# Per-engine semaphore clearing with earlier loads, and attention score weights formed after two tiles, in a macaron layer on eight cores

## The chip, the cores and the metric

The kernel runs on all 8 cores of one Trainium2 chip. Each core works on two of the 16 sequences and there is no traffic between cores. The metric is the device time of the slowest core in microseconds (us).

## The reference

With x of shape [16, 4096, 1024], 16 heads and a feed-forward width of 64 with 16 inner units for each channel:

```
x = x + 0.5 * ffn(layernorm(x));  x = x + attn(layernorm(x));  x = x + 0.5 * ffn(layernorm(x))
ffn(x):  s = x @ Win + bin;  h = relu(s[..., None] * W1 + b1);  g = sum_h(h * W2) + b2;  out = g @ Wout + bout
attn(x): q = x @ Wq + bq;  k = x @ Wk + bk
         q_w = softmax over tokens((q @ Wqa + bqa) / 8);  pooled_q = per head sum of q_w * q
         qk = k * pooled_q;  k_w = softmax over tokens((qk @ Wka + bka) / 8);  pooled_k = per head sum of k_w * qk
         out = (pooled_k * q) @ Wt + bt + q
```

## The kernel before

A core takes its two sequences one after the other (`si` 0 and 1). A sequence is 8 tiles of 512 tokens (`NT`, index `t`), a tile is 4 blocks of 128 tokens. Every sequence has three stages. In `phase_a` each tile is projected, runs through the first feed-forward part and gets its second layer norm's statistics and its query scores; `phase_b` does the two softmaxes over all tokens and makes one combined weight `m_s`; `phase_c` multiplies all tiles by it, adds the second feed-forward part and stores. The five engine programs (`sync_program`, `gpsimd_program`, `tensor_program`, `vector_program`, `scalar_program`) are written out by hand, each runs in its own order, and they meet at semaphores, `S[name]`. SP and POOL issue the DMAs; the others are PE, DVE and ACT.

**The opening.** POOL clears all 139 semaphores (L234 to L235) and then raises `go` (L236), for which every other engine waits. SP issues eleven loads (L205 to L215), first `wqf_s`, the transposed query weight in float32, 4 MB. POOL issues four small loads (L247 to L250: `wqab_s`, `wxt_s` from woutT_l, `wx_s` twice) and then the tiles of the first sequence, `xload`, L243. These cast float32 to bfloat16, as does everything on POOL's queue whose target is bfloat16. After tile 2 POOL waits for `v_wqc` and loads `wtT_l` (L255).

DVE's program begins with constants (L599 to L653) in which it waits for one load after another (L607 `ld_cols`, L612 `ld_woutT`, L615 `ld_eye`, and so on to `ld_rows1`). It then writes the centred feed-forward input weight `wa_s[:, :, 0:64]` (L658, `v_win`). ACT sums the eight parts of `wqf_s` (L1032, `s_wm`), DVE subtracts the mean and writes bfloat16 (L668, `v_wqc`). From that PE forms the **score weights**: the product of Wqa and the centred Wq (L294), the bias (L298), its transpose (L303), and the products of the result with Wout and with the columns (L310 to L317). DVE copies these out: L675, L677 into `wa_s[:, :, 66:82]`, L681 and L682 into `wx_s` (`v_wg`). Only after them does PE start `phase_a`.

**Stage A, first sequence.** The first sequence has no transposed load. PE transposes each tile (`turn`, L345; it needs `ld_xN` and `eyeb_s`) into two PSUM banks, blocks 0 and 2 through the one, which ACT copies (L1068), blocks 1 and 3 through the other, which DVE copies (L707). The projection (L379) multiplies a tile by `wa_s`, 82 columns: 64 feed-forward inputs, a row sum, a bout column, 16 scores. DVE copies the results (L732, L734), ACT's sums of squares (L1040) give the layer norm (L742, L1045, L1048), DVE writes `st_s` (L769). One tile later come `ffn_in` (L327), 16 inner units on DVE (L691) and their sum on PE (`ffn_sum`, L335), two tiles later the update of xN_s (L403, L782). The order on PE in step `k` is:

```python
project(k); ffn_in(k - 1); turn(k + 1); wg1(k - 2); ffn_sum(k - 1); x1(k - 2)
```

(short names for L379, L327, L345, L392, L335, L403). At `k == 3` follows `y0` (L407 to L415): PE waits for `wtT_l` and for DVE's updates, 64 matmuls (L411), a copy by DVE (L796). POOL's wkT_l load (L258) follows the last tile, wq_l (L260) waits for `v_y0`.

Of the kernel before, what the change touches and what calls it, by code (L numbers as in the profile page):

```python
# [15 lines left out]
D = 1024  # L16
# [23 lines left out]
def build_in(nseq, stk):  # L40
# [31 lines left out]
    def sbt(name, shape, dt=F32):  # L72
# [71 lines left out]
             "p_xt", "s_xt", "v_xt", "ld_wq", "ld_wk", "ld_wkT", "ld_wt", "ld_wqc", "d_wqc",  # L144
# [14 lines left out]
    go = stk.enter_context(nc.semaphore("sem_go"))  # L159

# [42 lines left out]
    def sync_program(e):  # L203
        e.wait_ge(go, 1)
        e.dma_start(out=wqf_s, in_=wqT_l).then_inc(S["ld_wqf"], 16)  # L205
        e.dma_start(out=winf_s, in_=win_l).then_inc(S["ld_win"], 16)
        e.dma_start(out=eyef_s[:], in_=eye_l).then_inc(S["ld_eye"], 16)
        e.dma_start(out=self_s[:], in_=sel_l).then_inc(S["ld_sel"], 16)
        e.dma_start(out=cols_s[:], in_=cols_l).then_inc(S["ld_cols"], 16)
        e.dma_start(out=inner_s[:], in_=inner_l).then_inc(S["ld_inner"], 16)  # L210
        e.dma_start(out=chan_s[:], in_=chan_l).then_inc(S["ld_chan"], 16)
# [3 lines left out]
        e.dma_start(out=setrow_s[:, D:2 * D], in_=rows_l[1:2, :]).then_inc(S["ld_rows1"], 16)  # L215
        e.wait_ge(S["v_wqc"], NCH)
# [16 lines left out]
    def gpsimd_program(e):  # L233
        for s in list(S.values()) + [go]:  # L234
            e.sem_clear(s)  # L235
        e.sem_inc(go, 1)  # L236
# [9 lines left out]

        e.dma_start(out=wqab_s[:], in_=wqa_l).then_inc(S["ld_wqa"], 16)  # L247
# [33 lines left out]
    def tensor_program(e):  # L281
        e.wait_ge(go, 1)
# [5 lines left out]
        mm.then_inc(S["p_mean"], 1)  # L288

        e.wait_ge(S["v_wqab"], 1)  # L290
        e.wait_ge(S["v_wqc"], NCH)
        for v in range(2):
            for c in range(NCH):
                mm = e.matmul(pb[2 + v][0:H, :], wqab_s[:, c, :], m_s[:, c, half(v)],  # L294
                              start=(c == 0), stop=(c == NCH - 1))
        e.wait_ge(S["v_const"], 1)
        for c in range(NCH):
            mm = e.matmul(pb[1][0:H, 0:1], wqab_s[:, c, :], colb_s[:, 0, c:c + 1],  # L298
                          start=(c == 0), stop=(c == NCH - 1))
        mm.then_inc(S["p_weff"], 1)  # L300
        e.wait_ge(S["v_weffx"], 2)
        for c in range(NCH):
            mm = e.matmul(pb[6][:, c * H:(c + 1) * H], pxc_s[0:H, blk(c)], eyeb_s[0:H, 0:H],  # L303
                          start=True, stop=True)
        mm.then_inc(S["p_wefft"], 1)
        e.wait_ge(S["v_weff"], 1)
        e.wait_ge(S["v_win"], 1)
        e.wait_ge(S["ld_woutT"], 16)
        for c in range(NCH):
            mm = e.matmul(pb[4][0:65, 0:NA], wxt_s[:, c, :], wa_s[:, c, :],  # L310
                          start=(c == 0), stop=(c == NCH - 1))
        e.matmul(pb[5][96:97, 0:NX], colb_s[:, 2, 0:1], wa_s[:, 0, 0:NX], start=True, stop=False)
        for c in range(NCH):
            e.matmul(pb[5][96:97, 65:66], colb_s[:, 3, c:c + 1], wa_s[:, c, 65:66],
                     start=False, stop=False, skip_group_check=True)
        for c in range(1, NCH):
            mm = e.matmul(pb[5][96:97, 0:NX], colb_s[:, 2, c:c + 1], wa_s[:, c, 0:NX],  # L317
                          start=False, stop=(c == NCH - 1))
        mm.then_inc(S["p_wg"], 1)
        e.wait_ge(S["v_wg"], 2)  # L320
        e.wait_ge(S["ld_row64"], 16)
# [27 lines left out]
        def phase_a(si):  # L349
# [5 lines left out]
            for k in range(NT + 4):  # L355
# [11 lines left out]
                if k < NT:  # L367
# [38 lines left out]
                if si == 0 and k == 3:  # L406
# [190 lines left out]
    def vector_program(e):  # L597
        e.wait_ge(go, 1)
# [58 lines left out]
        for c in range(NCH):  # L657
# [13 lines left out]
        e.wait_ge(S["p_weff"], 1)
        e.wait_ge(S["v_wmz"], 6)
        e.tensor_add(hc_s[:, 0:1], pb[1][0:H, 0:1], hb_s[:, 0:1])
        for v in range(2):
            e.tensor_copy(out=pxc_s[0:H, half(v)], in_=pb[2 + v][0:H, :]).then_inc(S["v_weffx"], 1)  # L675
# [557 lines left out]
```

## Time and profile before

| | |
|---|---|
| median of 3 runs | 1010.5 us (1009.74 to 1011.83) |
| profiled execution, its own time | 1008.25 us |
| its span (slowest core, core 7) | 1006.7 us; the other cores 1002.8 to 1006.5 us |
| busy: PE / DVE / ACT / POOL | 735.5 / 558.6 / 340.0 / 29.3 us |
| share of the last-ending chain | PE 59%, DVE 17%, issue 10%, ACT 8%, DMA 3% |
| mean granted TensorE clock, all cores | 0.799 to 0.805 |

A span runs from the first to the last instruction of one core; all times of rows are us from its start. The chain is followed back from the last instruction, at each step to what released it. The page's slices are 25.2 us each: PE is at 0, 3, 6 and 7 tenths in the first four, while DMA is at 5, 9, 9 and 9.

### The profile page before, as it was taken

The numbers are of one execution on the slowest core, as the hardware profiler recorded it, in microseconds if no ns is written. First come the engines' busy times: TensorE is split into PE (matmuls) and PEld (weight loads), VectorE is DVE, ScalarE is ACT, GpSimd is POOL, SyncE is SP. The second block draws the span as 40 slices with busy tenths as digits, with TensorE's granted clock in tenths as the row PEclk, the third lists the DMA queues.
The fourth block names the chain that finished last, engine by engine and source line by source line (L and its number), as shares of the span: only waits on it lengthen the run. The fifth ranks groups of instructions, "written<-read, shape, count | busy, mean of one in ns | idle before, by whom it ended". The sixth has DMA issues, their size and how long they took to land.

```text
span 1006.7 us, 16412 instructions; the slowest of 8 cores (1002.8 to 1006.7 us)
## 1 busy us (share of the span) xinstructions
PE 735.5 (73%) x5198; PEld 361.9 (36%) x5198; DVE 558.6 (55%) x1531; ACT 340.0 (34%) x675; POOL 29.3 (3%) x41
## 2 busy tenths in 40 slices
PE   0367777645459999999985778655449999999995
PEld 0154534213324444444432333213324444444441
DVE  3527577742242256666665687763242246666666
ACT  0458687430001122222223788550001123222221
POOL 1000000000000000000000100000000000000000
PEclk9977776655569999999995555556568999999996
DMA  5999780004300414888899990000700001222224
GB/s 166 173 181 169 124 141 1 1 1 79 90 1 1 64 22 106 172 172 167 173 181 213 160 165 2 1 0 15 154 1 1 1 2 63 98 91 85 85 84 167
DMA packets 37447, 89.88 MB, mean 89 GB/s; under 512 B 3506, under 2 KB 11954, under 8 KB 36724
## 3 DMA queue, kind: packets, MB, share of 16 engines
q0 software_dynamic: 25632, 44.34, 30.8%
q1 hardware_dynamic: 11732, 44.50, 11.9%
q8 instruction: 45, 0.74, 0.3%
q14 instruction: 38, 0.31, 0.1%
HBM read 97.51 MB, written 35.65 MB: 132 GB/s over the span
## 4 chain that ended last, share of the span: by engine, by line
PE 59%; DVE 17%; issue 10%; ACT 8%; DMA 3%; DVEq 1%; POOLq 1%; ACTq 0%; POOL 0%; SPq 0%
PE pb L548 22%; PE pb L335 8%; PE pb L513 6%; DVE xN_s L782 6%; ACT junk_s L1040 5%; PE pb L564 3%; PE pb L555 3%; PE pb L403 3%; DVE hbuf_s L691 2%; PE pb L433 2%; DMA wxt_s<-woutT_l 2%; PE pb L551 2%; PE pb L491 1%; PE pb L458 1%; DVE r_s L989 1%
## 5 line engine op out<-in xcount | busy, mean ns | idle before, releaser
L1040 ACT ACTIVATE junk_s<-xN_s 128x1024 bf16<-128x1024 bf16 x192 | 202.9, 1057 | 256.0 <-DVE xN_s L935 218.9
L548 PE MATMUL pb<-m_s,xT_s 128*128 128x512 bf16 x1024 | 257.7, 380 | 1.2 <-DVE mg_s L925 1.2
L935 DVE SCALAR_TENSOR_TENSOR xN_s<-pb,stat_r,xN_s 128x512 bf16<-128x512 f32 x128 | 96.0, 750 | 134.8 <-PE pb L555 134.8
L335 PE MATMUL pb<-hbuf_s,w2d_s 128*128 128x256 bf16 x512 | 118.0, 315 | 34.8 <-DVE hbuf_s L691 34.7
L691 DVE TENSOR_SCALAR hbuf_s<-sT_s,inner_s,nb_s 128x256 bf16<-128x256 bf16 x512 | 136.5, 346 | 8.4 <-ACT sT_s L1055 8.4
L548 PEld LDWEIGHTS pb<-m_s,xT_s 128*128 128x128 bf16 x1024 | 95.8, 97 | 121.0 <-issue 13.3
L551 PE MATMUL pb<-m_s,xT_s 128*128 128x66 bf16 x512 | 99.0, 193 | 0.0
L782 DVE TENSOR_TENSOR xN_s<-pb,xN_s 128x512 bf16<-128x512 f32 x128 | 83.4, 687 | 13.8 <-PE pb L403 10.5
L335 PEld LDWEIGHTS pb<-hbuf_s,w2d_s 128*128 128x128 bf16 x512 | 50.0, 100 | 104.8 <-issue 93.6
L403 PE MATMUL pb<-wx_s,gte_s 65*128 65x512 bf16 x128 | 66.5, 543 | 25.8 <-DVE xN_s L782 24.8
L989 DVE TENSOR_TENSOR r_s<-pb,xN_s 128x512 f32<-128x512 f32 x128 | 81.5, 680 | 6.6 <-PE pb L564 5.1
L513 PE MATMUL pb<-r_s 128*128 128x512 bf16 (+1 forms) x384 | 64.4, 331 | 14.0 <-DVE r_s L914 14.0
L551 PEld LDWEIGHTS pb<-m_s,xT_s 128*128 128x128 bf16 x512 | 49.4, 96 | 7.9 <-issue 0.3
L555 PE MATMUL pb<-mg_s,gte_s 97*128 97x512 bf16 x128 | 48.7, 380 | 0.0
L513 PEld LDWEIGHTS pb<-r_s 128*128 128x128 bf16 x384 | 29.8, 100 | 48.5 <-issue 20.8
L1116 ACT ACTIVATE m_s<-pb 128x512 bf16<-128x512 f32 (+1 forms) x24 | 11.4, 473 | 104.1 <-PE pb L513 104.1
L564 PE MATMUL pb<-wx_s,go_s 64*128 64x512 bf16 x128 | 42.8, 424 | 3.2 <-ACT go_s L1062 2.6
L920 DVE CAST m_s<-pb 128x512 bf16<-128x512 f32 (+1 forms) x24 | 12.9, 536 | 52.9 <-PE pb L513 52.9
L379 PE MATMUL pb<-wa_s,xT_s 128*128 128x82 bf16 x512 | 35.5, 260 | 9.1 <-DVE st_s L769 4.2
L403 PEld LDWEIGHTS pb<-wx_s,gte_s 65*128 65x128 bf16 x128 | 13.2, 105 | 72.5 <-issue 71.5
L1110 ACT ACTIVATE xs_s<-xs_s 128x512 f32<-128x512 f32 x4 | 2.5, 636 | 103.7 <-DVE xs_s L821 103.7
L379 PEld LDWEIGHTS pb<-wa_s,xT_s 128*128 128x128 bf16 x512 | 32.9, 137 | 12.9 <-issue 12.9
(179 smaller groups left out, 667.2 us busy)
## 6 DMA issues: line engine op xcount, KB each, us to landing
out<-r_s SPq DMA_DIRECT2D x64, 512.0 KB, 3.3
xN_s<-xN POOLq DMA_DIRECT2D x16, 1024.0 KB, 23.6
xT_s<-xT POOLq DMA_DIRECT2D x8, 1024.0 KB, 16.6
r_s<-wqT_l SPq DMA_DIRECT2D x1, 4096.0 KB, 16.6
r_s<-wkT_l POOLq DMA_DIRECT2D x2, 2048.0 KB, 29.4
r_s<-wq_l POOLq DMA_DIRECT2D x2, 2048.0 KB, 16.6
m_s<-wk_l POOLq DMA_DIRECT2D x2, 2048.0 KB, 15.9
r_s<-wt_l POOLq DMA_DIRECT2D x2, 2048.0 KB, 24.3
```

The source lines that it names most:

```text
L335: e.matmul(pb[7][:, 0:256], w2d_s[:, h, :], h_s[:, (FI * f + h) % NHS, :], start=(h == 0), stop=(h == FI - 1)).then_inc(S["p_dg"], 1)
L403: e.matmul(pb[u % 2][:], gte_s[0:65, blk(4 * t + u // 2)], wx_s[0:65, half(u % 2)], start=True, stop=True).then_inc(S["p_x1"], 1)
L513: mm = e.matmul(pb[u % 4][:, 0:cs.stop - cs.start], r2_s[:, j, blk(c)], r1_s[:, j, cs], start=(j == 0), stop=(j == NCH - 1))
L548: e.matmul(out[:], xT_s[:, k, c, blk(b)], m_s[:, c, half(v)], start=(c == 0), stop=False)
L551: e.matmul(ext, xT_s[:, k, c, blk(b)], m_s[:, c, D:ME], start=(c == 0), stop=False)
L555: e.matmul(out[:], gte_s[:, blk(4 * k + b)], mg_s[:, half(v)], start=False, stop=True).then_inc(S["p_mm"], 1)
L564: e.matmul(pb[2 * (i % 2) + v][:], go_s[:, blk(b)], wx_s[0:64, half(v)], start=True, stop=True).then_inc(S["p_o"], 1)
L691: e.tensor_scalar(out=h_s[:, n % NHS, :], in0=sT_s[:, f % 2, :], scalar1=inner_s[:, 0, h:h + 1], scalar2=nb1_s[:, h:h + 1], op0=ALU.mult, ...
L782: e.tensor_tensor(out=xN_s[:, b, half(u % 2)], in0=pb[u % 2][:], in1=xN_s[:, b, half(u % 2)], op=ALU.add).then_inc(S["v_x1"], 1)
L935: e.scalar_tensor_tensor(out=xN_s[:, nb, half(v)], in0=pb[pair + v][:], scalar=stats["r1"][:, nb:nb + 1], in1=xN_s[:, nb, half(v)], op0=AL ...
L989: e.tensor_tensor(out=ob_s[:, slot, half(v)], in0=pb[pair + v][:], in1=xN_s[:, nb, half(v)], op=ALU.add).then_inc(S["v_x3"], 1)
L1040: e.activation(out=junk_s[:], in_=xN_s[:, nb, :], func=AF.Square, bias=0.0, scale=1.0, accum_out=stats[key][:, nb:nb + 1]).then_inc(S["s_s ...
```

## The change

- Semaphores are no longer all cleared by POOL. SP clears the 11 of its own loads, issues five (`win_l`, `cols_l`, then `wqT_l`, `eye_l`, `inner_l`), clears 58 others and raises `go`; POOL clears 12, issues tile 0 and its four small loads, clears 58 others and raises `go`. The others wait for `go` to be 2.
- Tiles 1 to 7 are issued next, before the wait for `v_wqc`; `wtT_l` comes after all of them, and `y0` moves from `k == 3` to `k == 6`.
- PE starts `phase_a` right after the mean of Win. Tiles 0 and 1 are projected with 66 columns, without the scores. DVE centres Wq (`centred`) at the end of step 0. The score weights come at the end of step 1 on PE and DVE, and after them 64 matmuls of 16 columns give the scores of tiles 0 and 1 from `xT_s`.

```diff
+    sync_first = ["ld_win", "ld_cols", "ld_wqf", "ld_eye", "ld_inner", "ld_chan", "ld_sel", "ld_hb",
+                  "ld_wka", "ld_rows0", "ld_rows1"]
+    pool_first = ["ld_xN%d" % t for t in range(NT)] + ["ld_wqa", "ld_woutT", "ld_wout", "ld_row64"]
+    others = [n for n in names if n not in sync_first and n not in pool_first]
+    early = 2
...
     def sync_program(e):
-        e.wait_ge(go, 1)
+        for n in sync_first:
+            e.sem_clear(S[n])
+        e.dma_start(out=winf_s, in_=win_l).then_inc(S["ld_win"], 16)
+        e.dma_start(out=cols_s[:], in_=cols_l).then_inc(S["ld_cols"], 16)
         e.dma_start(out=wqf_s, in_=wqT_l).then_inc(S["ld_wqf"], 16)
...
+        e.dma_start(out=inner_s[:], in_=inner_l).then_inc(S["ld_inner"], 16)
+        for n in others[0::2]:
+            e.sem_clear(S[n])
+        e.sem_inc(go, 1)
+        e.dma_start(out=chan_s[:], in_=chan_l).then_inc(S["ld_chan"], 16)
...
     def gpsimd_program(e):
-        for s in list(S.values()) + [go]:
-            e.sem_clear(s)
-        e.sem_inc(go, 1)
+        for n in pool_first:
+            e.sem_clear(S[n])
...
+        xload(0, 0)
         e.dma_start(out=wqab_s[:], in_=wqa_l).then_inc(S["ld_wqa"], 16)
         e.dma_start(out=wxt_s[:, :, 0:FM], in_=woutT_l).then_inc(S["ld_woutT"], 16)
...
-        for t in range(NT):
+        for n in others[1::2]:
+            e.sem_clear(S[n])
+        e.sem_inc(go, 1)
+        e.wait_ge(go, 2)
+        for t in range(1, NT):
             xload(0, t)
-            if t == 2:
-                e.wait_ge(S["v_wqc"], NCH)
-                e.dma_start(out=r1_s[:, :, 0:D], in_=wtT_l).then_inc(S["ld_wtT"], 16)
+        e.wait_ge(S["v_wqc"], NCH)
+        e.dma_start(out=r1_s[:, :, 0:D], in_=wtT_l).then_inc(S["ld_wtT"], 16)
...
     def tensor_program(e):
...
+            for b in range(4 * early):
+                for c in range(NCH):
+                    mm = e.matmul(pb[5][:, b * H:(b + 1) * H], xT_s[:, b // 4, c, blk(b % 4)],
+                                  wa_s[:, c, NX:NA], start=(c == 0), stop=(c == NCH - 1))
+            mm.then_inc(S["p_late"], 1)
+            e.wait_ge(S["v_wg"], 2)
+            e.wait_ge(S["v_weff"], 2)
+            e.wait_ge(S["ld_row64"], 16)
...
+            if t == 0:
+                e.wait_ge(S["v_wmz"], 2)
...
+                    ncol = NX if si == 0 and k < early else NA
+                    if q == 0:
+                        e.wait_ge(S["v_win"], 1)
...
-                if si == 0 and k == 3:
+                if si == 0 and k == early - 1:
+                    score_weights()
+                if si == 0 and k == 6:
                     e.wait_ge(S["ld_wtT"], 16)
...
     def vector_program(e):
...
+            e.wait_ge(S["p_late"], 1)
+            e.tensor_copy(out=xs_s[:, 0:4 * early, 2:NS],
+                          in_=pb[5][:, 0:4 * early * H].rearrange("p (b h) -> p b h", h=H)
+                          ).then_inc(S["v_weff"], 1)
...
-                if si == 0 and k == 3:
+                if si == 0 and k == 0:
+                    centred()
+                if si == 0 and k == early - 1:
+                    score_weights()
+                if si == 0 and k == 6:
                     e.wait_ge(S["p_y0"], 1)
```

The order of the instructions shows where the parts went. First PE, in the kernel before, from its first matmul to the first projection (names are `out<-in`, then the output's shape and the count):

```order
L286 MATMUL pb<-hbuf_s,onesf_s 128x64 x8
L294 MATMUL pb<-m_s,wqab_s 16x512 x16
L298 MATMUL pb<-colb_s,wqab_s 16x1 x8
L303 MATMUL pb<-eyeb_s,hbuf_s 128x16 x8
L310 MATMUL pb<-wa_s,wxt_s 65x82 x8
L312 MATMUL pb<-wa_s,colb_s 1x66
L314 MATMUL pb<-wa_s,colb_s 1x1 x8
L317 MATMUL pb<-wa_s,colb_s 1x66 x7
L345 MATMUL pb<-eyeb_s,xN_s 128x128 x32
L379 MATMUL pb<-wa_s,xT_s 128x82 x32
```

And PE in the changed kernel, from the projection of tile 1 to that of tile 2:

```order
L408 MATMUL pb<-wa_s,xT_s 128x66 x32
L351 MATMUL pb<-eyeb_s,st_s 128x128 x2
L371 MATMUL pb<-eyeb_s,xN_s 128x128 x32
L359 MATMUL pb<-hbuf_s,w2d_s 128x256 x16
L311 MATMUL pb<-m_s,wqab_s 16x512 x16
L315 MATMUL pb<-colb_s,wqab_s 16x1 x8
L320 MATMUL pb<-eyeb_s,hbuf_s 128x16 x8
L326 MATMUL pb<-wa_s,wxt_s 65x82 x8
...
L340 MATMUL pb<-wa_s,xT_s 128x16 x64
L408 MATMUL pb<-wa_s,xT_s 128x82 x32
```

The score weights' matmuls have gone from ahead of the first transposes to behind tile 0's `ffn_sum`, with 64 new ones behind them and ahead of tile 2's projection.

DVE at the end of its constants, before:

```order
L658 SCALAR_TENSOR_TENSOR wa_s<-pb,hbuf_s 128x64 x8
L664 TENSOR_SCALAR wmean_s<-wmean_s 128x8
L668 TENSOR_SCALAR m_s<-r_s,wmean_s 128x1024 x8
L673 TENSOR_TENSOR hc_s<-pb,hb_s 16x1
L675 CAST hbuf_s<-pb 16x512 x2
L677 CAST wa_s<-pb 128x8x16
L681 CAST wx_s<-pb 65x82
L682 CAST wx_s<-pb 1x66
L707 COPY xT_s<-pb 128x8x128 x2
```

and now:

```order
L690 SCALAR_TENSOR_TENSOR wa_s<-pb,hbuf_s 128x64 x8
L749 COPY xT_s<-pb 128x8x128 x2
L775 COPY xs_s<-pb 128x4x2
L777 CAST xwin_s<-pb 128x256
L780 TENSOR_TENSOR stat_t<-xs_s 128x4
L785 SCALAR_TENSOR_TENSOR stat_t<-stat_t,stat_ss 128x4
L749 COPY xT_s<-pb 128x8x128 x2
L813 TENSOR_TENSOR st_s<-pb,stat_r 128x2x2x64
L697 TENSOR_SCALAR wmean_s<-wmean_s 128x8
L701 TENSOR_SCALAR m_s<-r_s,wmean_s 128x1024 x8
```

The centring of Wq (m_s) now stands behind tile 0's step instead of ahead of the first copy of a transposed block.

## Rows read from the trace of the kernel before

**Rows 1.** Chain of waits, first 250 us: start us, us, what

```profile
13.02 18.93 DMA wxt_s<-woutT_l
...
40.30 5.40 DVE m_s L668 x8
45.84 6.39 PE pb L294 x16
...
57.59 1.03 PE pb L345 x8
...
115.03 3.69 PE pb L411 x64
```

**Rows 2.** Line L235, POOL's clears

```profile
L235 POOLq EVENT_SEMAPHORE_RANGE_CLEAR  x139: 44/44/48, 1.5 to 11.6; - x139
```

**Rows 3.** Timeline of SP: start us, us, engine line op tiles

```profile
11.81 0.39 SPq L205 DMA_DIRECT2D r_s<-wqT_l  x1
...
13.76 0.61 SPq L209 DMA_DIRECT2D cols_s<-cols_l  x1
```

**Rows 4.** Timeline of POOL

```profile
12.33 0.69 POOL L247 DMA_DIRECT2D wqab_s<-wqa_l  x1 [11.63 <-issue]
...
14.93 0.83 POOL L243 DMA_DIRECT2D xN_s<-xN  x1
32.28 1.51 POOL L243 DMA_DIRECT2D xN_s<-xN  x2 [16.52 <-issue]
```

**Rows 5.** DMA issues of the first 130 us: KB each, us to landing

```profile
r_s<-wqT_l SPq DMA_DIRECT2D x1, 4096.0 KB, 16.6
...
wxt_s<-woutT_l POOLq DMA_DIRECT2D x1, 128.0 KB, 18.9
```

**Rows 6.** DMA issues from 14.5 to 16 us: the first tile

```profile
xN_s<-xN POOLq DMA_DIRECT2D x1, 1024.0 KB, 23.7
```

**Rows 7.** DMA queues from 17 to 25 us: packets, MB, share

```profile
q1 hardware_dynamic: 74, 2.42, 99.0%
q0 software_dynamic: 74, 0.02, 2.5%
```

**Rows 8.** DMA queue from 31.95 to 38.7 us

```profile
q0 software_dynamic: 555, 1.10, 106.7%
```

**Rows 9.** Timeline of DVE

```profile
18.69 3.47 DVE L606 MEMSET gte_s<- 1x4096 bf16 x1 [0.98 <-DVE wa_s L604]
...
32.04 0.19 DVE L613 TENSOR_SCALAR wxt_s<-cols_s 128x8 bf16<-128x8 f32 x1 [0.74 <-DMA wxt_s<-woutT_l]
...
61.84 0.69 DVE L707 COPY xT_s<-pb 128x1024 bf16<-128x1024 bf16 x1 [1.58 <-PE pb L345]
...
74.93 0.16 DVE L742 SCALAR_TENSOR_TENSOR stat_t<-stat_t,stat_ss 128x4 f32<-128x4 f32 x1 [1.15 <-ACT junk_s L1040]
```

**Rows 10.** Timeline of ACT

```profile
39.37 0.19 ACT L1032 ACTIVATION_READ_ACCUMULATOR junk_s<-r_s 128x1 f32 x1
...
66.67 1.00 ACT L1068 ACTIVATE xT_s<-pb 128x1024 bf16<-128x1024 bf16 x1
```

**Rows 11.** Timeline of PE

```profile
56.08 0.54 PE L317 MATMUL pb<-wa_s,colb_s 128*1 128x66 bf16 x7
...
62.78 1.39 PE L379 MATMUL pb<-wa_s,xT_s 128*128 128x82 bf16 x32 [1.05 <-DVE xT_s L707]
...
70.69 2.35 PE L379 MATMUL pb<-wa_s,xT_s 128*128 128x82 bf16 x32 [1.67 <-DVE st_s L769]
...
82.83 1.39 PE L379 MATMUL pb<-wa_s,xT_s 128*128 128x82 bf16 x32 [0.17 <-issue]
```

**Rows 12.** Windows of line L548: length, PE busy, PEld busy, clock, DMA

```profile
420.00:440.00 20.00, 15.29 (x62) 5.72 (x62) 1.00 0.97 173
```

**Rows 13.** Windows of line L491, the same columns

```profile
249.20:252.50 3.30, 3.24 (x104) 3.16 (x104) 0.50 0.99 281
```

**Rows 14.** Chain of waits from 242 to 265 us

```profile
252.45 4.12 issue
...
260.13 2.64 issue
```

More of the change, by code:

```diff
@@ L288, in tensor_program, with score_weights @@
         mm.then_inc(S["p_mean"], 1)
-        e.wait_ge(S["v_wqab"], 1)
-        e.wait_ge(S["v_wqc"], NCH)
-        for v in range(2):
+        def score_weights():
+            e.wait_ge(S["v_wqab"], 1)
+            e.wait_ge(S["v_wqc"], NCH)
+            e.wait_ge(S["v_win"], 1)
+            for v in range(2):
+                for c in range(NCH):
+                    mm = e.matmul(pb[v][0:H, :], wqab_s[:, c, :], m_s[:, c, half(v)],
+                                  start=(c == 0), stop=(c == NCH - 1))
+            e.wait_ge(S["v_const"], 1)
@@ L293, in tensor_program @@
             for c in range(NCH):
-                mm = e.matmul(pb[2 + v][0:H, :], wqab_s[:, c, :], m_s[:, c, half(v)],
+                mm = e.matmul(pb[5][0:H, 0:1], wqab_s[:, c, :], colb_s[:, 0, c:c + 1],
                               start=(c == 0), stop=(c == NCH - 1))
[L296 to L300, printed above, removed]
@@ L320, in tensor_program @@
-        e.wait_ge(S["v_wg"], 2)
-        e.wait_ge(S["ld_row64"], 16)
+            mm.then_inc(S["p_weff"], 1)
+            e.wait_ge(S["v_weffx"], 2)
+            for c in range(NCH):
+                mm = e.matmul(pb[5][:, c * H:(c + 1) * H], pxc_s[0:H, blk(c)], eyeb_s[0:H, 0:H],
+                              start=True, stop=True)
+            mm.then_inc(S["p_wefft"], 1)
+            e.wait_ge(S["v_weff"], 1)
+            e.wait_ge(S["ld_woutT"], 16)
+            for c in range(NCH):
+                mm = e.matmul(pb[0][0:65, 0:NA], wxt_s[:, c, :], wa_s[:, c, :],
+                              start=(c == 0), stop=(c == NCH - 1))
@@ new lines, in score_weights @@
+            e.matmul(pb[1][96:97, 0:NX], colb_s[:, 2, 0:1], wa_s[:, 0, 0:NX], start=True,
+                     stop=False)
+            for c in range(NCH):
+                e.matmul(pb[1][96:97, 65:66], colb_s[:, 3, c:c + 1], wa_s[:, c, 65:66],
+                         start=False, stop=False, skip_group_check=True)
+            for c in range(1, NCH):
+                mm = e.matmul(pb[1][96:97, 0:NX], colb_s[:, 2, c:c + 1], wa_s[:, c, 0:NX],
+                              start=False, stop=(c == NCH - 1))
@@ L671, in vector_program @@
[L671 to L675, printed above, removed]
-        e.wait_ge(S["p_wefft"], 1)
-        e.tensor_copy(out=wa_s[:, :, NX:NA],
-                      in_=pb[6][:, 0:NCH * H].rearrange("p (c h) -> p c h", h=H)).then_inc(
-            S["v_weff"], 1)
-        e.wait_ge(S["p_wg"], 1)
@@ L681, in vector_program, with centred @@
[L681 to L682 removed]
+        def centred():
+            e.wait_ge(S["s_wm"], NCH)
+            e.tensor_scalar(out=wmean_s[:, 1, :], in0=wmean_s[:, 0, :], scalar1=-1.0 / D,
+                            scalar2=None, op0=ALU.mult).then_inc(S["v_wm"], 1)
+            e.wait_ge(S["v_wm"], 1)
+            for c in range(NCH):
+                e.tensor_scalar(out=m_s[:, c, 0:D], in0=wqf_s[:, c, :],
+                                scalar1=wmean_s[:, 1, c:c + 1], scalar2=None,
+                                op0=ALU.add).then_inc(S["v_wqc"], 1)
@@ new lines, in score_weights @@
+        def score_weights():
+            e.wait_ge(S["p_weff"], 1)
+            e.wait_ge(S["v_wmz"], 6)
+            e.tensor_add(hc_s[:, 0:1], pb[5][0:H, 0:1], hb_s[:, 0:1])
+            e.wait_ge(S["p_dg"], FI * (early - 1))
+            for v in range(2):
+                e.tensor_copy(out=pxc_s[0:H, half(v)], in_=pb[v][0:H, :]).then_inc(
+                    S["v_weffx"], 1)
+            e.wait_ge(S["p_wefft"], 1)
+            e.tensor_copy(out=wa_s[:, :, NX:NA],
+                          in_=pb[5][:, 0:NCH * H].rearrange("p (c h) -> p c h", h=H)).then_inc(
+                S["v_weff"], 1)
+            e.wait_ge(S["p_wg"], 1)
+            e.tensor_copy(out=wx_s[0:65, D:D + NA], in_=pb[0][0:65, 0:NA]).then_inc(S["v_wg"], 1)
+            e.tensor_copy(out=wx_s[96:97, D:D + NX], in_=pb[1][96:97, 0:NX]).then_inc(
+                S["v_wg"], 1)
+            e.wait_ge(S["p_late"], 1)
+            e.tensor_copy(out=xs_s[:, 0:4 * early, 2:NS],
+                          in_=pb[5][:, 0:4 * early * H].rearrange("p (b h) -> p b h", h=H)
+                          ).then_inc(S["v_weff"], 1)
```

56 lines of the change are left out of this document (15 added, 41 removed).

## The prediction

> **What bounds the kernel now.** I read the chain of waits over the first 250 us first, because everything that the change moves lies there. It shows one line of work with hardly a gap: POOL's clears, the load of woutT, DVE's constants, the centring of Wq, the score weights on PE, and only at 57.59 us the first transposes [rows 1]. The clears end at 11.6 us, 139 of them in 10.1 us, 0.073 us each [rows 2]. The two loads that decide next are issued behind them: wqT_l at 11.81 us [rows 3], landed 16.6 us later at 28.4, and woutT_l at 13.02 us [rows 1], landed 18.9 us later at 31.9 [rows 5]. DVE takes up its constants at 32.04 us [rows 9], which was waiting for woutT. Tile 0 has been in SBUF since 38.6 us (14.93 + 23.7) [rows 4, 6], 19 us before PE touches it. So PE's start is late because of the order of the programs and not because of tile 0. From there on the timelines of PE, DVE and ACT give the times of tiles 0 to 2, up to the projection of tile 2 at 82.83 us [rows 11]. At that point the two kernels meet again: behind it both do the same work in the same order, apart from y0. So the sum is the shift of that instruction.
>
> **Start of the loads.** SP clears 11 semaphores (0.8 us from 1.5) and issues two loads first, at about 0.49 us each (four issues lie between 11.81 and 13.76 [rows 3]). wqT_l is issued at 3.3 us, 8.5 earlier. POOL clears 12 (0.9 us), so tile 0 is issued at 2.4 us, 12.5 earlier. Its five issues take 3.4 us, as from 12.33 to 15.76 [rows 4], and 58 clears 4.2 us, so `go` is 2 at 10.0 us; SP is there by 9.0. DVE begins 1.7 us earlier, and its memsets end at 20.5 instead of 22.2 [rows 9]. SP's own clears are not in the trace; I take POOL's 0.073 us for them. If they were twice as slow, wqT_l would come 0.8 us later and `go` 2.4 us.
>
> **When the loads land.** Now tile 0 competes with wqT. Between 17 and 25 us the two queues moved 74 packets each, one for one, wqT's of 32 KB and small ones of POOL's queue [rows 7]. POOL's queue alone moved 555 packets in 6.75 us, 0.0122 us each, so tile 0's 512 take 6.2 us [rows 8]. wqT has 128 packets; about 90 of tile 0's pass between them, 1.1 us, and wqT lands at 3.3 + 16.6 + 1.2 = 21.1 us. The other 420 need 5.1 us and some 0.9 for SP's small loads between them: tile 0 lands at 27.1. woutT_l, now behind it on the same queue, landed 3.5 us behind wqT before and lands 3.5 behind tile 0 now: 30.6 us. That is only 1.3 us earlier than before. From below, tile 0 costs it nothing: 19.9 + 3.5 = 23.4. From above, the queue needs as long behind wqT as it did for tile 0 with all that was ahead (38.6 - 28.4 = 10.2): 31.3. I take 30.6, nearest to the measured rate.
>
> **DVE's constants and tile 0.** From woutT's landing to the centring DVE needed 8.0 us (32.04 to about 40.0 [rows 1, 9]); it ends at 38.6 now, and then copies transposed blocks at once. Block 1 takes 0.7 us, then PE transposes block 3, 1.0 and 0.3 of handshakes, and from DVE's last copy to the projection it was 0.94 us (61.84 to 62.78 [rows 9, 11]). The projection of tile 0 starts at 41.5 us, 21.3 earlier. ACT does not hold it: its sums end 11.1 us after wqT's landing (39.56 - 28.4 [rows 10]), at 32.2; it then waits for DVE's constants until about 35 and has copied blocks 0 and 2 by 38.5. The squares of tile 0 take 4.8 us (61.84 to 66.67 [rows 9, 10]), to 43.3.
>
> **Tile 1.** ACT starts the first copy of tile 1 when PE has projected tile 0 and transposed, at about 44.0. Before, the projection of tile 1 came 4.0 us after that copy's start (66.67 to 70.69 [rows 10, 11]), so now at 48.0, 22.7 us earlier. The centring now stands behind this on DVE, 5.7 us (5.40 and 0.3 for the mean): DVE comes to tile 1's results at 53.5 and to its L742 at 54.6. What waits for DVE there is tile 2's block 3 and the inner units of tile 0; ACT's squares of tile 1 are done by then, for which DVE idled before [rows 9]. From L742 to PE's projection of tile 2 it was 7.9 us (74.93 to 82.83); with ACT and PE ahead I take 7.4. Tile 0's sum on PE ends at 62.0, **20.8 us earlier**. Of the gain so far 1.9 us are lost to the centring.
>
> **The score weights, now on the path.** Sixteen matmuls of 512 columns took 6.39 us [rows 1]. In a stretch granted the full clock, 62 of that width took 15.29 us, 0.247 each [rows 12], which makes 4.0 us. PE has just done the inner sums and not been idle for 13 us; I take 5.0. The Trainium skill (TensorE: Matmul & The Clock Gate, Back-to-back issue gap) states 426.7 ns at 1.2 GHz and 215.7 ns at 2.4 GHz for this width; by the page the sixteen would be an estimated 6.8 or 3.5 us. The row of the cold case agrees within 7%, the other is slower by 15%. Then from 52.2 (45.84 + 6.39) to 56.6 [rows 1, 11] the bias, two copies, the transpose and the products: 4.4 us, unchanged. New are 64 matmuls of 16 columns; of that form 104 took 3.24 us even at a clock of 0.50 [rows 13], so 2.0 us, at most 3.7 at the pace of y0's 64 [rows 1]. The last copy and handshakes are 0.8 us, as 56.6 to 57.59 without one copy. Sum 5.0 + 4.4 + 2.0 + 0.8 = **12.2 us**, with ends 11.2 and 15.3.
>
> **Others.** Narrower projections of tiles 0 and 1 I cost at nothing. y0 costs the same 3.7 us and its waits at step 6 as at step 3 [rows 1]. wtT_l needs tiles 1 to 7 ahead of it, 7 x 6.2, and the write of wqc_d beside them, about 7, so it lands near 95 us, long before step 6 (past 150). wq_l comes some 50 us later, near 190, and is needed after 220. The tiles come faster (6.2 us) than the stage uses them (over 14): tile 1 lands at about 37 to 40, before the 43 at which PE wants it. If that cover were gone, each us of a late tile would be one of the path.
>
> **The sum.** 20.8 - 12.2 = 8.6 us, rounded to 8.5. The profiled execution took 1008.25 us, 1.55 more than its span; it would take 999.8. The median of the runs lies 2.25 us above it: **1002.0 us**. A measurement can tell about 0.2%, 2 us, from no change.
>
> **Rivals.**
> *woutT does not wait for tile 0.* Then DVE's constants end near 31.5 and ACT's sums at 32.2 set the pace; 6 us more are gained, 996. The one-for-one row [rows 7] is between two queues and not within one, and speaks against it. Chance 0.1.
> *Half clock and later loads.* The score weights take 15.3, tile 2's projection 2.35 instead of 1.39 us [rows 11], woutT lands at 31.3: 3.1, 1.0 and 0.7 less gained, about 1006.7. For it speaks that the clock falls easily in this stage. Chance 0.16.
> *The gain is eaten.* Tile 1 or tile 0 comes 6 us later than worked out, since POOL can keep only few loads outstanding: it issued the second tile only at 32.28 us, 16.52 idle [rows 4]. Then 1008 to 1011, no change. Chance 0.07.
> *PE runs out of instructions, slower than before.* In a run of 16-column matmuls PE stood for 4.12 and 2.64 us with nothing to wait for [rows 14], after some 250 instructions in 3.3 us. The new 64 matmuls and the projection behind them are close to 200 instructions in a row, in a stretch where DMA is full. With both stalls (6.8 us) on top of 15.3 and 1.0 for the half-clock projection it is 23.1 against 20.8: 1012.8. It decides where the block costs over 20.8 us. Against it speaks that the block before them is slow, so that the buffer fills. Chance 0.05. The Trainium skill (Runtime: NRT & Kernel Launch, Instruction fetch mechanics) states that fetching is hidden by the engine's issue rate; by that rule this rival had no chance. The row of 4.12 us speaks against the rule, so it keeps some.
> My forecast has 0.62, from 998.5 to 1005.5.
>
> **How the numbers follow.** The range of 996.5 to 1007 leaves out half of the first rival, and the last two. Faster by over 0.2%: 0.62 + 0.10 + 0.16 = 0.88. The third gives the same, 0.07, and the last slower, 0.05.
>
> **What would show it.** In the profile after: DVE's first constant from woutT (L645 now) near 30.7 us (wrong if under 27 or over 33); tile 0's projection near 41.5, tile 1's near 48.0; DVE's centring of 5.4 us in front of tile 1's results; the sixteen 512-column matmuls at about 62; tile 2's projection at 74.3. The forecast is wrong if that last one is not 8.5 us earlier, or if the distance from it to the end of the span is not the same 924 us as before.

## The result and the profile after

| | before | changed |
|---|---|---|
| median of the runs | 1010.5 us (1009.74 to 1011.83, 3 runs) | 998.13 us (997.43 to 999.37, 4 runs) |
| ratio to before | | 0.9876 [0.9861, 0.9891] |
| profiled execution | 1008.25 us | 997.43 us |
| its span, slowest core | 1006.7 us | 995.9 us |

The change makes the kernel faster by 1.24%, some 12.4 us. The forecast was 1002.0 us, 8.5 us faster. The two profiled executions differ by 10.8 us: the kernel before was in its profile 2.25 us below its median, the changed one 0.7. Some executions fall in a slower state, in which part of the cores have a lower granted clock, and all medians here leave them out.

The page of the changed kernel gives span and busy times:

```profile
span 995.9 us, 16564 instructions; the slowest of 8 cores (987.2 to 995.9 us)
...
PE 736.8 (74%) x5262; PEld 366.8 (37%) x5262; DVE 558.4 (56%) x1532; ACT 340.2 (34%) x675; POOL 29.4 (3%) x41
```

The chain of waits of the changed kernel, on its slowest core (3; before it was core 7), over the first 100 us (start us, us, what):

```profile
3.79 0.89 POOL xN_s L254
4.68 0.53 POOL wqab_s L259
5.21 24.88 DMA wxt_s<-woutT_l
...
41.17 1.92 PE pb L408 x32
...
61.65 3.61 PE pb L311 x16
...
69.59 1.82 PE pb L340 x64
```

Against [rows 1] the load of woutT starts 7.8 us earlier and takes 6 us longer. The projection of tile 0 (L408) is at 41.17 instead of 62.78, and the score weights (L311) are at 61.65 behind tile 0's sum, instead of at 45.84 ahead of everything. The longer load shows in DVE's timeline (start us, us, engine line op, in brackets the idle time and its releaser):

```profile
10.18 0.17 DVE L631 MEMSET onesf_s<- 128x128 f32 x1 [10.18 <-POOLq L265]
...
30.18 0.19 DVE L645 TENSOR_SCALAR wxt_s<-cols_s 128x8 bf16<-128x8 f32 x1 [9.36 <-DMA wxt_s<-woutT_l]
...
48.13 5.39 DVE L701 TENSOR_SCALAR m_s<-r_s,wmean_s 128x1024 bf16<-128x1024 f32 x8
```

DVE is released at 10.18, and now waits 9.36 us for woutT, where it waited 0.74 [rows 9]. The centring stands between the two tiles. PE's timeline of the same core up to tile 2:

```profile
61.65 3.61 PE L311 MATMUL pb<-m_s,wqab_s 128*16 128x512 bf16 x16
...
69.53 1.87 PE L340 MATMUL pb<-wa_s,xT_s 128*128 128x16 bf16 x64
72.47 0.23 PE L408 MATMUL pb<-wa_s,xT_s 128*128 128x82 bf16 x1 [1.07 <-DVE xs_s L722]
72.99 2.28 PE L408 MATMUL pb<-wa_s,xT_s 128*128 128x82 bf16 x31 [0.29 <-issue]
```

The projection of tile 2 starts at 72.47 instead of 82.83 (each on its slowest core; as a mean over the cores the shift is 9.8 us). The windows of PE in that stretch (us, PE busy, granted clock, DMA share) say why its parts cost what they do:

```profile
57.30:61.60 4.30, 4.15 (x16) 0.57 1.09 226
61.60:65.30 3.70, 3.65 (x24) 1.00 1.06 215
65.30:69.50 4.20, 1.84 (x38) 0.80 1.07 241
69.50:72.40 2.90, 1.90 (x66) 0.50 1.08 211
72.90:75.20 2.30, 2.21 (x33) 0.50 1.06 205
```

The sixteen wide matmuls ran at the full clock of 2.4 GHz, behind 4.2 us in which PE was busy without a gap. After that PE waited for DVE in between, and the narrow matmuls and tile 2's projection ran at half: 2.28 us for 31 of them instead of 1.39 for 32 [rows 11]. In the profile of before three of the eight cores ran this projection slower than that as well; its means are 1.7 us before and 2.4 now.

Where the difference arises, as means over the eight cores of the profiled executions (start of the first instruction, us):

| | before | changed | earlier by |
|---|---|---|---|
| projection of tile 2 | 82.7 | 72.9 | 9.8 |
| projection of tile 3 | 97.9 | 89.4 | 8.5 |
| PE's first matmul of the first softmax (L420, now L452), end of stage A of sequence 0 | 216.5 | 207.7 | 8.8 |
| first product of the combined weight, behind both softmaxes (L513, now L545) | 294.2 | 283.3 | 10.9 |
| end of the span | 1005.1 | 993.7 | 11.4 |

Stage A gives 8.8 us, near the forecast. Then a further 2 us and more appear **behind** it, where the change touches nothing. They come from the key scores of sequence 0 (L523 and L525 now, L491 and L493 before), 288 matmuls of 16 columns with their weight loads, 576 instructions. The chain of waits of the changed kernel there (core 3):

```profile
241.38 0.36 PE pb L523 x8
...
246.09 0.21 PE pb L523 x8
246.30 3.09 issue
249.58 0.22 PE pb L523 x8
...
251.99 0.21 PE pb L523 x8
```

One pause, and 10.9 us in all (up to the start of the last matmul). Before, there were two pauses in the same work, 4.12 and 2.64 us [rows 14], and 14.7 us in all on that core. The means over the cores are 14.0 us before and 10.8 now. In the same stage 1.0 us is lost between the first softmax and the key scores, so that 2.1 of these 3.2 us arrive at the next row of the table; what takes the 1.0 stays open. Between those two pauses of before lie 128 matmuls, and each has its weight load: 256 instructions of PE.

What ends such a pause can be seen in the DMA queues. One of them carries packets of 16 KB and is called `instruction`. These are the queues of the kernel before, core 7, from 252 to 257 us, around its long pause (queue, kind: packets, MB, share):

```profile
q1 hardware_dynamic: 77, 1.20, 66.2%
q0 software_dynamic: 84, 0.17, 29.5%
q8 instruction: 1, 0.02, 1.1%
```

The one packet of that queue runs from 254.26 to 255.17, and PE goes on at 256.57. In the pause of the changed kernel it runs from 246.83 to 247.82, and PE goes on at 249.39. It is so at all 139 pauses of over 0.25 us in the key scores of sequence 0, over all cores of the thirteen profiles of this case, and at the 27 stops behind the first matmul of tile 2's projection: PE goes on 0.7 to 1.6 us, in the median 1.4, after the end of a packet of 16 KB. PE stands there because its next instructions have not arrived.

### The profile page after: what moved, and what is told of

It is laid out like the page before. It is cut to its first block, busy times and chain, and to the rows that moved or that the text cites. A ratio compares the mean times of both kernels' runs of the same rounds, so it can differ in the third digit from the quotient of the medians.

```text
span 995.9 us, 16564 instructions; the slowest of 8 cores (987.2 to 995.9 us)
## 1 busy us (share of the span) xinstructions
PE 736.8 (74%) x5262; PEld 366.8 (37%) x5262; DVE 558.4 (56%) x1532; ACT 340.2 (34%) x675; POOL 29.4 (3%) x41
## 3 DMA queue, kind: packets, MB, share of 16 engines
q1 hardware_dynamic: 11732, 44.50, 12.2%
## 4 chain that ended last, share of the span: by engine, by line
PE 63%; DVE 17%; issue 9%; ACT 6%; DMA 3%; DVEq 1%; ACTq 0%; POOL 0%; POOLq 0%; SPq 0%
PE pb L580 23%; PE pb L359 10%; PE pb L545 6%; DVE xN_s L826 6%; PE pb L596 3%; PE pb L587 3%; DVE hbuf_s L733 3%; PE pb L433 3%; DMA wxt_s<-woutT_l 2%; ACT junk_s L1088 2%; PE pb L465 2%; PE pb L583 2%; PE pb L523 1%; PE pb L490 1%; PE pb L408 1%
## 5 line engine op out<-in xcount | busy, mean ns | idle before, releaser
L826 DVE TENSOR_TENSOR xN_s<-pb,xN_s 128x512 bf16<-128x512 f32 x128 | 83.0, 688 | 12.6 <-PE pb L433 10.2
L433 PE MATMUL pb<-wx_s,gte_s 65*128 65x512 bf16 x128 | 63.0, 515 | 28.1 <-DVE xN_s L826 27.4
L545 PE MATMUL pb<-r_s 128*128 128x512 bf16 (+1 forms) x384 | 63.7, 329 | 14.0 <-DVE r_s L962 14.0
L1164 ACT ACTIVATE m_s<-pb 128x512 bf16<-128x512 f32 (+1 forms) x24 | 11.4, 474 | 105.7 <-PE pb L545 105.7
L545 PEld LDWEIGHTS pb<-r_s 128*128 128x128 bf16 x384 | 29.7, 99 | 48.0 <-issue 19.9
L371 PE MATMUL pb<-eyeb_s,xN_s 128*128 128x128 bf16 x256 | 24.0, 266 | 29.5 <-DVE eyeb_s L648 16.4
L408 PE MATMUL pb<-wa_s,xT_s 128*128 128x82 bf16 (+1 forms) x512 | 36.6, 265 | 10.5 <-DVE st_s L813 4.7
L968 DVE CAST m_s<-pb 128x512 bf16<-128x512 f32 (+1 forms) x24 | 12.9, 537 | 52.2 <-PE pb L545 52.2
L408 PEld LDWEIGHTS pb<-wa_s,xT_s 128*128 128x128 bf16 x512 | 33.9, 141 | 14.3 <-issue 14.3
```

The costliest lines, as they stand in the source:

```text
L408: mm = e.matmul(pb[4][:, b * NA:b * NA + ncol], xT_s[:, k, c, blk(b)], wa_s[:, c, 0:ncol], start=(c == 0), stop=(c == NCH - 1))
L433: e.matmul(pb[u % 2][:], gte_s[0:65, blk(4 * t + u // 2)], wx_s[0:65, half(u % 2)], start=True, stop=True).then_inc(S["p_x1"], 1)
L545: mm = e.matmul(pb[u % 4][:, 0:cs.stop - cs.start], r2_s[:, j, blk(c)], r1_s[:, j, cs], start=(j == 0), stop=(j == NCH - 1))
L826: e.tensor_tensor(out=xN_s[:, b, half(u % 2)], in0=pb[u % 2][:], in1=xN_s[:, b, half(u % 2)], op=ALU.add).then_inc(S["v_x1"], 1)
```

## Experiments

Theory A at the start was the prediction's sum: loads and order of the work bring the projection of tile 2 forward, and nothing else changes. After the result, theory A also said that PE stands for instructions at fixed places of its stream, 256 apart (boundaries, below), and that the change moved the key scores against them by 131 instructions (128 for the 64 new matmuls and their weight loads, and 3 waits).

### The loads alone (e1_loads_only)

The kernel before, with the new clearing and first loads; the score weights, wtT and y0 stay where they were.

```diff
-        e.wait_ge(go, 1)
+        for n in sync_first:
+            e.sem_clear(S[n])
...
+        xload(0, 0)
...
+        e.wait_ge(go, 2)
+        for t in range(1, NT):
```

> The new clearing and the new order of the loads alone, with the score weights where they were. My theory: DVE's constants still start when woutT lands (about 30.2 us instead of 32.04), the centring and the score weights follow as before, so the first transposes start near 55.8 us instead of 57.6 and the kernel gains 1.5 to 2.5 us (ratio about 0.998). Rival, that the earlier loads carry the gain: wqT lands 6 us earlier, and 5 us or more are gained (ratio 0.995 or less).

Measured: 1007.9 us, ratio 0.9974 [0.9961, 0.9988], 2.6 us faster. The projection of tile 2 comes at 79.4 instead of 82.7, and stage A ends 2.3 us earlier. The key scores keep their long pause, and a second one on seven cores. By themselves the loads are worth little, since woutT, behind tile 0 in POOL's queue, holds back DVE's constants.

### The order alone (e2_order_only)

The changed kernel with the clears and the first loads of before.

```diff
-        for n in pool_first:
-            e.sem_clear(S[n])
+        for s in list(S.values()) + [go]:
+            e.sem_clear(s)
+        e.sem_inc(go, 1)
...
-        xload(0, 0)
...
-        for t in range(1, NT):
+        for t in range(NT):
```

> The moved score weights (and y0, wtT behind all tiles) alone, with the clearing and the first loads as before. My theory: DVE's constants start at about 32.0 us, tile 0's projection at about 43.0 instead of 41.2, tile 2's near 74.5, so about 1.9 us less than the full change gains: 10 to 11 us (ratio about 0.990). Rival: without the earlier loads the centring or tile 1 are late and less than 6 us are gained.

Measured: 1005.25 us, 0.9945 [0.993, 0.996], 5.5 us faster, about half of what was expected. The projection of tile 2 is at 77.4, stage A ends only 2.4 us earlier, and the rest is the key scores: they take 11.2 us with one pause, since PE's stream ahead of them is that of the changed kernel. PE's timeline of this run, core 7:

```profile
40.43 1.86 PE L358 MATMUL pb<-eyeb_s,xN_s 128*128 128x128 bf16 x16 [6.10 <-DMA xN_s<-xN]
...
77.85 0.23 PE L395 MATMUL pb<-wa_s,xT_s 128*128 128x82 bf16 x1 [1.07 <-DVE xs_s L709]
79.63 2.28 PE L395 MATMUL pb<-wa_s,xT_s 128*128 128x82 bf16 x31 [1.55 <-issue]
```

Two things are new. PE waited 6.10 us for **tile 0 itself**, landed at 40.2: once the score weights are out of the way, tile 0 is no longer in SBUF long before PE wants it, as in [rows 4, 6]. And PE stands 1.55 us behind the first matmul of tile 2's projection with nothing to wait for (1.0 to 3.2 us on the eight cores). So the two halves of the change need each other. Alone they give 2.6 and 5.5, together 12.4, each within about 1.5 us. At the end of stage A, where the key scores play no part, it is 2.3 and 2.4 alone and 8.8 together: some 4 us come only from having both.

### Waits that do nothing: the position in the stream (e4_after_pad, e5_before_pad, e9_after_pad64)

Three kernels put waits for a semaphore that is long set into PE's program, behind the mean of Win, where PE then waits for DVE for 12 to 16 us in any case. The first two:

```diff
         mm.then_inc(S["p_mean"], 1)
+        for _ in range(125):
+            e.wait_ge(S["v_ones"], 1)
```

(changed kernel; in the kernel before it is 131 of them.)

> The changed kernel with 125 more instructions on PE, waits on a semaphore long reached, behind the mean of Win where PE idles for 16 us; with the 131 that the change itself puts ahead of the key scores this makes 256. Theory A, that the gain in stage B comes from where PE's instruction stream is cut for fetching: the key scores of the first sequence have two pauses again (about 4 and 2 us) instead of one of 3, the distance between the two softmaxes of sequence 0 goes from 45.8 back to about 48 us, and the kernel takes 1.5 to 4 us more than the changed one, about 1000.5. Theory B, that the pauses depend on something else (transfers, the clock): one pause, no difference beyond 1 us.

> The kernel before with 131 such waits at the same place (PE waits there for DVE's centring). Theory A: the key scores of the first sequence show one pause of about 3 us as in the changed kernel, the distance between the softmaxes of sequence 0 falls from 48.0 to about 46 us, ratio about 0.997 (2 to 4 us gained), with nothing else changed. Theory B: pauses and time as before, ratio 0.999 to 1.001.

Measured: the changed kernel with the waits takes 1001.44 us, 0.9913 [0.9896, 0.993], and the kernel before with them 1007.52 us, 0.997 [0.9957, 0.9984]. The same handling makes the one slower by 3.3 to 4.2 us, against the ratios of 0.9871 to 0.988 that the changed kernel had in its three measurements, and the other faster by 3. Stage A does not move: in the padded changed kernel the projection of tile 2 is at 72.4. The chain of waits of that kernel in the key scores, core 3:

```profile
241.15 4.40 issue
245.73 0.21 PE pb L525 x8
...
249.11 0.72 issue
249.83 0.34 PE pb L525 x7
```

The two pauses of before are back, behind the same 13 rounds of nine matmuls and the same 256 instructions apart, though the second is short on this core (0.4 to 3.2 us on the eight). The key scores take 13.9 us, as before the change. In the padded kernel before, core 7, the chain has one:

```profile
246.23 0.36 PE pb L493 x8
...
251.15 3.64 issue
254.79 0.20 PE pb L495
...
257.62 0.21 PE pb L493 x8
```

It comes after 20 rounds, where the changed kernel has its own, and the key scores take 11.2 us. What decides is the position in PE's stream: but for the waits, no tensor, transfer or amount of work differs.

The half dose, 64 waits at the same place in the changed kernel:

> The changed kernel with 64 waits of TensorE for a semaphore that is long set, ahead of the score weights: half the dose of e4_after_pad. Theory A (position in TensorE's stream): the key scores of sequence 0 now meet their first boundary some 39 instructions in and the next 256 later, at 295 and 551 of 576: two or three pauses, the last too near the end to be long; the key scores take between 10.8 us (changed kernel) and 14.0 (e4_after_pad), total 0 to 3 us above the changed kernel. Theory B (any added instruction ahead costs by its own time, in proportion to its number): half of what e4_after_pad lost, 1.0 to 1.8 us, and the key scores unchanged in their pauses at the same matmuls as in the changed kernel.

Measured: 1001.28 us, 0.9902 [0.9886, 0.9917], against 998.84 us and 0.988 [0.9863, 0.9897] for the changed kernel on the same chip, of which this was expected:

> The changed kernel again, on the same chip as the two others, to compare them with: 998 to 1000 us, 0.987 to 0.989 of the kernel before.

The key scores take 13.5 us on average and meet their first pause some 295 instructions in. PE's timeline, core 4:

```profile
242.35 0.23 PE L525 MATMUL pb<-wkt_s,xT_s 128*128 128x16 bf16 x3
246.03 0.30 PE L525 MATMUL pb<-wkt_s,xT_s 128*128 128x16 bf16 x5 [3.46 <-issue]
```

It is 64 instructions ahead of the pause of the changed kernel, as the place in the stream asks for; a second pause of 0.4 to 3.2 us follows 256 instructions later on every core. That is against theory B, which had the pauses stay where they were. The total loss of 2.4 us, against 3.3 to 4.2 with twice the waits, is too uncertain to say whether it goes by their number. A boundary 39 or 103 instructions into the key scores costs nothing. The first one at 234 or more costs on every core, and the next, 256 later, on nearly every one.

### Small loads ahead of tile 0 (e3_small_first)

```diff
-        xload(0, 0)
         e.dma_start(out=wqab_s[:], in_=wqa_l).then_inc(S["ld_wqa"], 16)
...
+        xload(0, 0)
```

> The changed kernel with POOL's four small loads ahead of tile 0 again. Theory: on POOL's queue transfers go in order, and woutT, which DVE's constants wait for, is held by tile 0. It lands near 25.5 us instead of 30.2, tile 0 near 32.4 instead of 28.6; tile 0's projection starts near 38.0 instead of 41.2, and the kernel is 2 to 3 us faster than the changed one. Rival: tile 0, now last, or ACT's sums hold PE just as long, no difference (within 1 us).

Measured: 998.45 us, 0.9878 [0.9859, 0.9898]: the same time as the changed kernel (998.37 us, 0.9871 [0.9854, 0.9888] on the same chip), and not the 2 to 3 us less that were expected. The first step goes as expected, since the projection of tile 0 comes at 36.9 instead of 41.0. At tile 2's 3.6 us are left, at tile 3's 2.2, at the end of stage A 1.6. PE's timeline on core 7 shows one place where it goes:

```profile
69.77 0.23 PE L408 MATMUL pb<-wa_s,xT_s 128*128 128x82 bf16 x1 [1.07 <-DVE xs_s L722]
73.03 2.28 PE L408 MATMUL pb<-wa_s,xT_s 128*128 128x82 bf16 x31 [3.03 <-issue]
```

This stop is the longest of the eight cores. They stand for 0.29 to 3.03 us there, 1.3 on average, and that is nearly all of the 1.4 us lost from tile 2 to tile 3. On core 7 the packet on the `instruction` queue took 1.85 us, where most take 0.9 to 1.3.

### The constants of woutT later (e7_wout_late)

The other way round: DVE's constants that need woutT, sel, wka, hb and the rows move into the score weights, so that nothing of tiles 0 and 1 waits for them.

```diff
-        e.wait_ge(S["ld_woutT"], 16)
-        e.tensor_scalar(out=wxt_s[:, :, 64], in0=cols_s[:, 3, :], scalar1=0.5, scalar2=None,
-                        op0=ALU.mult)
...
+            e.wait_ge(S["ld_woutT"], 16)
+            e.tensor_scalar(out=wxt_s[:, :, 64], in0=cols_s[:, 3, :], scalar1=0.5, scalar2=None,
+                            op0=ALU.mult)
```

> The changed kernel with DVE's constants in another order: those that need woutT, sel, wka, hb and the rows are made when DVE waits for the score weights, the scaling of Wqa ahead of the centring, and chan is issued with the first loads of SP. Theory: DVE goes on near 24 to 26 us, when eye and inner have landed, ACT's sums (to 33.2 us) bound the start, tile 0's projection starts near 38.0 us and the kernel is 3 us faster than the changed one. Rival: the loads of eye, inner and chan are held by tile 0's packets on the same engines, 1 us or less.

Measured: 998.31 us, 0.9873 [0.9856, 0.9889], the same again, and not the 3 us less that were expected. The projection of tile 0 is at 37.6, of tile 2 at 70.1, of tile 3 at 88.1 (changed kernel 89.3), with stops of 0.8 to 1.7 us at tile 2's projection on seven cores. Two different ways to feed PE 3.5 to 4 us sooner both end stage A less than 2 us before the changed kernel: beyond tile 2 the earlier start is mostly eaten, in part by waiting for instructions.

### One tile instead of two ahead of the score weights (e6_one_tile)

```diff
-    early = 2
+    early = 1
```

> The changed kernel with early = 1: score weights after one tile, 32 late matmuls instead of 64. Theory A, that the centring on DVE and the score weights on PE stand in series in both, with little beside them: tile 2's projection comes within 1 us of the 72.9 us of the changed kernel (perhaps 1 us earlier, by the 32 matmuls less). Theory B, that tile 1's projection and transposes cover the centring: PE waits 6 us longer for the centring, tile 2's projection comes 5 us later. In both the pauses of the key scores move, since PE has 64 instructions and some waits less, so the total may differ by up to 3 us from what stage A shows.

Measured: 1001.55 us, 0.9908 [0.989, 0.9925], 3.2 us slower than the changed kernel on that chip. Tile 2's projection is at 77.2 on average, 4.3 us later. PE's timeline, core 3:

```profile
41.41 1.92 PE L408 MATMUL pb<-wa_s,xT_s 128*128 128x66 bf16 x32 [1.16 <-DVE xT_s L749]
...
54.66 6.40 PE L311 MATMUL pb<-m_s,wqab_s 128*16 128x512 bf16 x16 [7.59 <-DVE m_s L701]
...
78.53 1.39 PE L408 MATMUL pb<-wa_s,xT_s 128*128 128x82 bf16 x32 [0.17 <-issue]
```

With one tile PE stands 7.59 us for the centring and then does the sixteen matmuls in 6.40 us instead of 3.61. Tile 1's transposes and inner sums do two things in the changed kernel: they cover DVE's centring, and PE comes to the score weights without a stop: theory B holds here. The position plays in as well, both ways: 64 instructions fewer stand ahead of the key scores, a boundary lies 167 instructions into them, and five of the eight cores pause there too (key scores of 11.0 to 15.7 us). In sequence 1 the shift leaves one pause where the changed kernel has two, and the key scores take 10.6 us instead of 12.9.

### Both boundaries moved (e8_both_pads)

Small loads first, 64 waits as above, and 192 more in steps 7 to 9 (tiles 5 to 7, not 2 and 3 as the expectation has it), so that the key scores lie as in the changed kernel and tile 2's projection is off its boundary.

```diff
-        xload(0, 0)
...
+        xload(0, 0)
...
+        for _ in range(64):
+            e.wait_ge(S["v_ones"], 1)
...
+                    for _ in range({7: 32, 8: 64, 9: 96}.get(k, 0) if si == 0 else 0):
+                        e.wait_ge(S["v_ones"], 1)
```

> Tile 0 behind POOL's four small loads, as in e3_small_first, and TensorE's waits for a semaphore that is long set placed at two spots: 64 ahead of the score weights, and 192 more inside tiles 2 and 3 (ahead of three of their softmax statistics' waits), 256 in all. Theory A (TensorE stands at fixed numbers of instructions, each 256 apart, and longer where the DMA engines are loaded): the pause at tile 2's projection moves off it, because that boundary now falls 64 instructions earlier, inside the 64 late matmuls or ahead of them; the key scores of sequence 0 lie against the boundaries as in the changed kernel, since 256 more is the same phase, and take 10.5 to 11.5 us with one pause. Each wait costs TensorE some 10 to 20 ns, 256 of them 3 to 4 us, though those at the statistics lie in time in which TensorE waits anyway. End of stage A 204 to 207 us from the start of the span on average (changed kernel 207.65, e3_small_first 206.05), total 995.5 to 999.5 us. Theory B (the pauses come from what the DMA queues or the semaphores do at that time, not from the position in the stream): nothing moves but the cost of the waits: tile 2's projection still stands up to 3 us, and the total is 0 to 3 us above e3_small_first.

Measured: 1004.28 us, 0.9934 [0.992, 0.9947], slower than expected. PE's timeline, core 4:

```profile
69.50 2.35 PE L410 MATMUL pb<-wa_s,xT_s 128*128 128x82 bf16 x32 [1.07 <-DVE xs_s L726]
...
180.55 0.43 PE L426 MATMUL pb<-wx_s,gte_s 65*128 65x82 bf16 x4 [6.56 <-issue]
...
200.60 0.43 PE L426 MATMUL pb<-wx_s,gte_s 65*128 65x82 bf16 x4 [9.94 <-issue]
```

The stop at tile 2's projection is gone, and tile 3 is projected at 86.1 (87.2 with the small loads first alone). The key scores again have one pause and take 11.4 us. Both steps of theory A hold, but its total does not: a wait for a semaphore that is set costs PE 0.10 us (64 in 6.56, 96 in 9.94), not the 10 to 20 ns that the expectation took, and of the second 192 little is covered: the end of stage A comes at 213.5, 7.4 us later than with the small loads first alone. This version of the kernel is no gain; the 64 to 131 waits of the other three kernels cost nothing only because PE waits for DVE there.

## Why the prediction was right, and where it missed

- **Start of the loads.** wqT was issued at 2.82 us (forecast 3.3), and tile 0 at 3.79 (2.4); between its clears and the first load POOL stood 1.5 us that no row of before showed. DVE was released at 10.18 (10.2). Right, within 1.4 us.
- **Landing.** woutT took 24.88 us and released DVE at 30.18 (forecast 30.7); tile 0 landed at 28.6 (27.1), wqT at 22.0 (21.1). The times that one packet for one between the queues and order within POOL's gave were met, and the rival in which woutT does not wait for tile 0 did not. The kernel with the small loads first gives it from the other side, with woutT ahead and tile 0's projection at 36.9.
- **Tiles 0 and 1.** Projections at 41.17 and 48.09 (41.5 and 48.0), centring 5.39 us from 48.13, the sum of tile 0 done at 61.6 (62.0).
- **The score weights.** 10.8 us instead of 12.2. The term that was too large is the sixteen wide matmuls, 3.61 us instead of 5.0: they ran at the full clock, behind busy inner sums. The step took a mean of the two levels; with the row of the full clock [rows 12] it would have been 4.0. The Trainium skill (TensorE: Matmul & The Clock Gate, Wait — 56ns, not 53.3ns?) gives 215.7 ns for this width at 2.4 GHz, and 3.61/16 = 226 ns agrees within 5%. The new 64 cost 1.87 (2.0). So tile 2's projection comes 9.8 us earlier on average (10.4 on the slowest cores), and the 8.5 that the prediction named as its sign was missed.
- **Behind it.** Tile 2's own step takes 1.3 us longer than before. Some 0.7 of them are its projection, 2.4 us instead of 1.7 on average: it now runs slow on every core, where before it did on three (2.28 instead of 1.39 us on the slowest ones, and 0.29 us of waiting for instructions); the rest stays open. The prediction had the half clock as part of a rival, not of the sum. Moving y0 was neutral within half a us, as said. What tile 2 cost and what the score weights gave nearly cancel, and that stage A ends 8.8 us earlier, so near the forecast, is luck to that extent.
- **The step that failed** is the sentence that behind the projection of tile 2 both kernels do the same work, so that the shift of that instruction is the sum. The work is the same and the instructions are not where they were: 131 more of them stand ahead of the key scores, and with it one of the two pauses goes. That is worth some 3 us, taken away and given back by waits alone. The time of 998.13 us lies in the stated range of 996.5 to 1007 all the same, but just outside the 998.5 to 1005.5 that the forecast's own mechanism was given. The last test that it named, a distance of 924 us from tile 2's projection to the end, is the wrong test: on the two slowest cores it is 923.9 and 923.4, while on the mean of the cores it fell by 1.6, since 1.3 lost at tile 2 and 3 gained at the key scores partly cancel in it.
- **The rival of missing instructions** had the right mechanism at the wrong sign. PE does stop at a boundary right behind the new 64 matmuls: on one or two cores in each of the three profiles of the changed kernel, for 0.29 to 1.66 us, and for up to 3.2 in other kernels. Elsewhere the same effect made the kernel faster. It was read from [rows 14], but its place was only asked for near the new code and not in the rest of the stream. The Trainium skill (Runtime: NRT & Kernel Launch, Instruction fetch mechanics) describes instructions as fetched in blocks of 16 KiB, 256 of them; the spacing of the pauses and the size of the packets that end them agree. By its rule that the fetch hides behind issue there would be none of 3.09 us; the row decides.
- **The other rivals.** *Half clock and later loads* came true in one half only (the projection), and *the gain is eaten* not at all: tile 1 was in time.

What is not settled: of the 12.4 us between the medians, 11.4 are seen in the means of the profiled spans. Why two kernels that start tile 0 four us sooner lose it again by the end of the run is shown only in part, the stop at tile 2's projection; the rest lies within what one profile of each differs by (three of the changed kernel have mean spans of 993.7, 994.5 and 995.7). That the stop is longer because the transfers of the tiles delay the fetch fits the windows with a full DMA share and the packet of 1.85 us, but it was not tried by itself.

## What to carry to other kernels

A change that adds or removes instructions shifts every later one, and long runs of short matmuls pay at places that are fixed in the stream, so a difference of a few us far behind an edit may be neither noise nor a merit of it; as many waits as instructions were added, in a covered place, tell. So does the trace by itself: look whether a packet on the `instruction` queue ends shortly before the engine goes on. A load that is early enough today may set the pace once the work ahead of it is moved, so the halves of a change can be worth more together than apart. Work that becomes critical costs what the clock at its new place makes it, and that is read from what PE does just before.

## What the runs showed of the hardware

- PE stands for instructions at places 256 apart in its stream, in runs of 16-column matmuls of which nine take 0.24 us. In the key scores of sequence 0 the first stop of such a run takes 2.0 to 5.6 us and the next 0.4 to 3.7. Where such a place lies 39 or 103 instructions into the run it costs nothing; at 167 it costs on five of eight cores, at 234, 295 and 360 on all.
- At 166 such stops PE went on 0.7 to 1.6 us, in the median 1.4, after the end of a 16 KB packet on the queue `instruction`.
- A wait for a set semaphore costs PE 0.10 us (64 in 6.56 us, 96 in 9.94).
- Between POOL's 12 clears and the issue of its first load lay 1.5 us that no engine or semaphore explains.
- A load of 128 KB behind a tile of 1 MB on the same queue took 24.88 us, and DVE waited 9.36 us for it. Ahead of the tile, in the kernel with the small loads first, it took 20.2.
